# A 16-chunk state-space stage: the loop over its middle chunks written out as straight-line code

## Chip, cores, metric

One Trainium2 chip, one core. The metric is the device time of one execution in microseconds; the kernel before is given as the median of three runs.

## What is computed

Four blocks follow each other on `x` (2 sequences of 4096 tokens, 512 wide), each added to its input: a state-space block (Mamba), a sum of eight 512x512 products, a chunked linear attention, and a routed spline layer. The change touches the first alone. Cut to what matters:

```python
proj = layernorm(x) @ in_proj_w                      # 512 -> 2 x 1024
hidden, gate = split(proj)
u = silu(causal_conv4(hidden) + conv_b)
dt, B, C = split(u @ x_proj_w)                       # 128, 16, 16; each RMS-normed
dt = softplus(dt @ dt_proj_w + dt_proj_b)
s[t] = exp(dt[t] * A) * s[t-1] + dt[t] * u[t] * B[t] # 16 states for each of 1024 channels
y[t] = sum_n s[t, n] * C[t, n] + u[t] * D
x1 = x + (y * silu(gate)) @ out_proj_w
```

## The kernel before

`mamba_block` works in chunks of 512 tokens: `NI` = 8 along a sequence, times two sequences, so `NCH` = 16 chunks, numbered `c = i * BATCH + b`. All five engines run their own instruction lists, written out by hand, and meet on semaphores that only count up. A chunk has `U` = 32 steps; a step `k` takes one group of 128 channels and four of its states:

- TensorE fills the banks `BU` with dt*u*B (`b_product`, line 737, 32 matmuls in 32-row tiles). There is one `BU`, so step `k`+1 may be filled only when the scans of step `k` are done.
- ScalarE writes exp(dt*A) into a ring of four buffers `s` (line 501).
- VectorE runs four scans (line 651), which read `s` and `BU` and write `s`, then keeps the last column as `state` (line 656).
- GpSimd multiplies `s` by C (line 335); `Cb`, C spread over 128 rows, comes by a transfer that SyncE issues (line 219).
- TensorE sums over the states into `Y` (`y_sum`, line 754).

Between these, each engine has its share of side work, placed on fixed steps by tables (`GATE_AT`, `HID_AT`, `OUT_AT` and others): the output projection of the chunk before, the gates of this one, and normalization, projection (line 683), convolution (lines 536 to 544), x-projection and the first dt of the chunk after. So a chunk's list has no seam to the next.

Every engine hands its `body(i, b, c, first, last)` to `periods`, which emits it. Values that a wait compares with are worked out from `c`, for example `wait(dve, dbu_ready, c * U + k + 1)`; `wait` is a helper at line 25, so most waits and what they need stand in the trace under that line. Where `i` is a Python number the value is a constant; where it is the loop's counter, it is an expression in a register, and so are the addresses of the transfers from `x` and to `x1`. The loop of `periods` (line 197) covers `i` = 1 to 6, two chunks to a turn.

Of the kernel before, what the change touches and what calls it, by code (L numbers as in the profile page):

```python
# [58 lines left out]
def mamba_block(nc, x, in_w, chan, xproj_w, dt_w, out_w, eye, tokmask, x1):  # L59

    BATCH, SEQ, HID = x.shape
# [10 lines left out]
    NI = SEQ // T  # L72
    NCH = BATCH * NI
# [7 lines left out]
    with ctx:  # L81
# [110 lines left out]

        def periods(eng, body):

            for b in range(BATCH):
                body(0, b, b, b == 0, False)
            with eng.Fori(1, NI - 1) as i:
                for b in range(BATCH):
                    body(i, b, i * BATCH + b, False, False)
            for b in range(BATCH):  # L200
                body(NI - 1, b, (NI - 1) * BATCH + b, False, b == BATCH - 1)

        @block.sync
        def _(sp):
# [38 lines left out]
            def body(i, b, c, first, last):  # L243
                i_prev, b_prev, c_prev = (i, 0, c - 1) if b else (i - 1, 1, c - 1)
                i_next, b_next = (i + 1, 0) if b else (i, 1)
                for k in range(U):
# [33 lines left out]
                    if k == 29 and not last:  # L280
                        store_bc(steady, c, 1 - b)

            periods(sp, body)
            sp.wait_ge(bc_stored, 16 * NCH)
            for j in range(NT):
# [6 lines left out]
        def _(pool):  # L292
# [28 lines left out]
            def body(i, b, c, first, last):  # L321
                for k in range(U):
# [17 lines left out]
                    if k in (28, 29, 30) and not last:  # L340
                        nq = k - 28
                        wait(pool, dbu_ready, c * U + 26 + 2 * nq)
                        spread_b(c + 1, nq)

            periods(pool, body)

        @block.scalar
        def _(act):
# [93 lines left out]
            def body(i, b, c, first, last):  # L442
# [52 lines left out]
                for k in range(U):  # L495
# [13 lines left out]
                    early(k)  # L509

            periods(act, body)

        @block.vector
# [1377 lines left out]
```

## Time and profile before

| | |
|---|---|
| median of 3 runs | 5543.72 us (5543.46 to 5544.86) |
| the profiled execution | 5545.57 us; its span 5543.6 us |
| TensorE busy | 4955.6 us, 89% of the span |
| VectorE busy | 4611.2 us, 83% |
| GpSimd busy | 3148.7 us, 57% |
| ScalarE busy | 2636.9 us, 48% |
| TensorE's granted clock, mean | 0.958 |

Busy time counts the engine's own work. Register, branch and semaphore instructions are the sequencer's; they are not counted as busy, and where the profile names them the engine has a q behind its name (DVEq). The idle time of an engine is the gap before an instruction, with what ended it.

### The profile page before, as it was taken

Reading aid. Unit: us, or ns where it says so; the run is one execution under the profiler, and the core shown is the slowest. Engines: PE = TensorE matmul, PEld = TensorE weight load, DVE = VectorE, ACT = ScalarE, POOL = GpSimd, SP = SyncE. Lnnn points to the kernel's source line nnn. Section 1 sums busy time; section 2 is a strip of 40 time slices with the busy share of each in tenths; the row PEclk is TensorE's granted clock in tenths of the full one; section 3 lists DMA queues with packets and bytes.
Section 4 is the critical chain, followed back from the end, with each engine's and each line's share of the span. In section 5 each row is a group of like instructions: output and inputs, shape, how many; then the busy total and the mean of one; then the engine's idle time right before and its main releaser. Section 6 shows DMA issues by size and latency. Waiting matters only on the chain. (4 is left out here: it accounts for less than half of the span.)

```text
span 5543.6 us, 108449 instructions
## 1 busy us (share of the span) xinstructions
PE 4955.6 (89%) x41157; PEld 2941.5 (53%) x41157; DVE 4611.2 (83%) x7532; ACT 2636.9 (48%) x4244; POOL 3148.7 (57%) x1611
## 2 busy tenths in 40 slices
PE   6899999999999999999999999974899999999922
PEld 3354444454445444454444444432688888888822
DVE  3988889888898888988889888884688888888888
ACT  3655656556565565655656556551233333333300
POOL 1676766767667676676766767662244444434323
PEclk9999999999999999999999999987899999999955
DMA  2222222212222222222222222223110000101034
GB/s 82 81 96 73 100 79 90 96 73 100 81 89 96 73 100 84 85 97 73 100 85 85 96 73 100 81 88 133 37 31 28 29 29 28 31 26 31 22 124 140
DMA packets 139999, 422.20 MB, mean 76 GB/s; under 512 B 38368, under 2 KB 39904, under 8 KB 106592
## 3 DMA queue, kind: packets, MB, share of 16 engines
q1 hardware_dynamic: 136672, 411.75, 21.1%
q8 instruction: 337, 5.52, 0.4%
q10 hardware_dynamic: 2816, 3.51, 0.2%
q14 instruction: 174, 1.43, 0.1%
HBM read 361.99 MB, written 53.22 MB: 75 GB/s over the span
## 5 line engine op out<-in xcount | busy, mean ns | idle before, releaser
L335 POOL TENSOR_TENSOR s<-s,Cb 128x1024 f32<-128x1024 f32 x1024 | 2395.0, 2360 | 1081.9 <-DVE state L656 1070.4
L651 DVE TENSOR_TENSOR_SCAN s<-s,state,BU 128x512 f32<-128x512 f32 x2048 | 2452.9, 1260 | 423.4 <-PE BU L737 387.1
L501 ACT ACTIVATE s<-dt,ch 128x512 f32<-128x512 f32 x2048 | 1305.6, 712 | 776.3 <-PE Y L754 774.7
L754 PE MATMUL Y<-s,ident 64*64 64x512 f32 x8192 | 1010.7, 609 | 78.5 <-POOL s L335 77.6
L683 PE MATMUL PJ<-xnT,w_in 128*128 128x512 f32 x2048 | 946.9, 606 | 9.0 <-ACT dtuT L367 5.7
L737 PEld LDWEIGHTS BU<-spread,dtuT 32*128 32x128 f32 x16384 | 512.4, 189 | 528.8 <-DVE s L651 403.2
L737 PE MATMUL BU<-spread,dtuT 32*128 32x128 f32 x16384 | 610.9, 286 | 146.4 <-DVE s L651 141.0
L683 PEld LDWEIGHTS PJ<-xnT,w_in 128*128 128x128 f32 x2048 | 370.1, 190 | 479.0 <-issue 424.2
L754 PEld LDWEIGHTS Y<-s,ident 64*64 64x64 f32 x8192 | 279.1, 134 | 572.8 <-issue 535.2
L728 PE MATMUL PJ<-w_out,u 128*128 128x512 f32 x1024 | 471.7, 604 | 8.3 <-ACT xnT L371 6.7
L728 PEld LDWEIGHTS PJ<-w_out,u 128*128 128x128 f32 x1024 | 184.5, 189 | 242.9 <-issue 225.3
L1103 POOL TENSOR_TENSOR x1t<-x1t,bias_b 128x512 f32<-128x512 f32 x64 | 82.8, 1294 | 397.4 <-DVE xa L1286 397.4
L544 DVE SCALAR_TENSOR_TENSOR u<-hid,ch,u 128x512 f32<-128x512 f32 x384 | 287.6, 749 | 19.1
L694 PE MATMUL PJ<-w_xp,u 128*128 128x160 f32 x1024 | 253.0, 404 | 9.6 <-issue 6.5
L694 PEld LDWEIGHTS PJ<-w_xp,u 128*128 128x128 f32 x1024 | 243.1, 329 | 27.2 <-issue 20.8
L1108 POOL TENSOR_TENSOR xf<-xf,gamma_b 128x512 f32<-128x512 f32 x64 | 81.5, 1273 | 305.3 <-DVE xf L1475 305.3
L1484 DVE TENSOR_TENSOR scm<-bank,decay 128x512 f32<-128x512 f32 x256 | 159.0, 684 | 71.1 <-PE bank L1593 71.1
L1554 PE MATMUL bank<-w_high_o,aTs 128*128 128x512 f32 x512 | 179.9, 412 | 0.0
L1116 POOL TENSOR_TENSOR qk_all<-rc,rs 128x512 f32<-128x512 f32 x64 | 82.1, 1283 | 172.1 <-DVE rs L1502 172.1
L367 ACT COPY dtuT<-PJ 128x512 f32<-128x512 f32 x128 | 68.8, 587 | 231.8 <-PE PJ L723 231.8
L1554 PE MATMUL bank<-w_high_f,xaT 128*128 128x512 f32 x512 | 177.1, 407 | 1.5 <-DVE xaT L1291 1.4
L1291 DVE TENSOR_TENSOR xaT<-bank,xaT 128x512 fp32r<-128x512 f32 x64 | 44.2, 691 | 161.2 <-ACT xaT L1158 161.2
(219 smaller groups left out, 7171.7 us busy)
## 6 DMA issues: line engine op xcount, KB each, us to landing
Cb<-bc SPq DMA_DIRECT2D x256, 1024.0 KB, 4.8
res<-in_x SPq DMA_DIRECT2D x64, 256.0 KB, 4.8
x<-res SPq DMA_DIRECT2D x64, 256.0 KB, 5.0
x1t<-x SPq DMA_DIRECT2D x64, 256.0 KB, 2.6
out<-r_t SPq DMA_DIRECT2D x64, 256.0 KB, 2.0
xt<-in_x SPq DMA_DIRECT2D x31, 512.0 KB, 5.7
x_all<-out SPq DMA_DIRECT2D x16, 512.0 KB, 4.2
scm<-out SPq DMA_DIRECT2D x16, 512.0 KB, 4.6
```

The lines of the kernel that those rows point to most:

```text
L335: nc.gpsimd.tensor_tensor(pair, pair, Cb[q % 2][:, 2 * part * T:2 * part * T + 2 * T], ALU.mult).then_inc(z_ready, 1)
L501: nc.scalar.activation(s[k % SLOTS][:, n, :], dt[p % 2][:, gi, :], ACT.Exp, scale=ch[:, 2 * p + gi, 7 + 4 * nq + n:8 + 4 * nq + n]).then_i ...
L544: last_ = nc.vector.scalar_tensor_tensor(out, h_[:, tap:tap + T], ch[:, m, tap:tap + 1], out, ALU.mult, ALU.add)
L651: nc.vector.tensor_tensor_scan(s[k % SLOTS][:, n, :], s[k % SLOTS][:, n, :], BU[:, n::4], state[:, b, k, n:n + 1], ALU.mult, ALU.add).then ...
L683: last_ = nc.tensor.matmul(bank[:], w_in[:, kb, lo:lo + P], xnT[:, kb, :], start=(kb == 0), stop=(kb == KB - 1))
L694: last_ = nc.tensor.matmul(bank[:, tb % 2 * SP_:(tb % 2 + 1) * SP_], by_block(u[slot][:, g, :])[:, tb], w_xp[:, g, :], start=(g == 0), sto ...
L728: last_ = nc.tensor.matmul(bank[:], u[slot][:, g, j * P:(j + 1) * P], w_out[:, g, :], start=(g == 0), stop=(g == G - 1))
L737: last_ = nc.tensor.matmul(BU[:, i * T:(i + 1) * T].rearrange("p (t b n) -> p b t n", b=TB, n=4)[:, tb], dtuT[rows, gi, tb, :], spread[row ...
L754: last_ = nc.tensor.matmul(Y[r][y_rows(r, gi), :], ident[rows, rows], s[(k_even + gi) % SLOTS][rows, n, :], start=False, stop=(n == 3 and ...
L1103: nc.gpsimd.tensor_tensor(x1t[s_][:], x1t[s_][:], bias_b[:], ALU.add).then_inc(S["x1b_ready"], 1)
L1484: nc.vector.tensor_tensor(scm[:, r, :, :].rearrange("p k n -> p (k n)"), bank(f"sc{r}")[:], decay[:, r, :, :].rearrange("p k n -> p (k n)" ...
L1554: last_ = nc.tensor.matmul(b_[:], src[part][:, k, :], wt, start=(k == 0 and i == 0), stop=(k == KB - 1 and i == 2))
```

## The change

`periods` emits each of the 16 chunks in turn with plain numbers; there is no loop in this stage any more. The bodies, their order, buffers, transfers and semaphore counts are as before.

```diff
         def periods(eng, body):
 
-            for b in range(BATCH):
-                body(0, b, b, b == 0, False)
-            with eng.Fori(1, NI - 1) as i:
-                for b in range(BATCH):
-                    body(i, b, i * BATCH + b, False, False)
-            for b in range(BATCH):
-                body(NI - 1, b, (NI - 1) * BATCH + b, False, b == BATCH - 1)
+            for c in range(NCH):
+                body(c // BATCH, c % BATCH, c, c == 0, c == NCH - 1)
```

## Rows read from the trace of the kernel before

**Rows 1.** The page: span, and busy time (share of the span) of each engine.
```profile
span 5543.6 us, 108449 instructions
PE 4955.6 (89%) x41157; PEld 2941.5 (53%) x41157; DVE 4611.2 (83%) x7532; ACT 2636.9 (48%) x4244; POOL 3148.7 (57%) x1611
```

**Rows 2.** The page's costliest groups: count, busy us, mean ns; idle before, releaser.
```profile
L651 DVE TENSOR_TENSOR_SCAN s<-s,state,BU 128x512 f32<-128x512 f32 x2048 | 2452.9, 1260 | 423.4 <-PE BU L737 387.1
...
L737 PE MATMUL BU<-spread,dtuT 32*128 32x128 f32 x16384 | 610.9, 286 | 146.4 <-DVE s L651 141.0
```

**Rows 3.** Waits of the state-space stage, 123 to 3800: us, times, longest.
```profile
PEld BU L737 <- DVE s L651: 403.2, 339, 4.7
DVE s L651 <- PE BU L737: 387.1, 274, 5.7
```

**Rows 4.** Windows, scans alone (length, busy, count): chunks 0 to 3; 13; 14; 2 to 13.
```profile
123.14:352.58 229.44, 153.28 (x128) 0.94 0.19 72
352.58:581.88 229.30, 153.30 (x128) 1.00 0.25 88
581.88:812.06 230.18, 153.29 (x128) 1.00 0.25 88
812.06:1043.28 231.22, 153.29 (x128) 1.00 0.24 88
...
3118.64:3350.72 232.08, 153.31 (x128) 1.00 0.24 87
3350.72:3579.87 229.15, 153.31 (x128) 1.00 0.25 91
581.88:3350.72 2768.84, 1839.61 (x1536) 1.00 0.25 88
```

**Rows 5.** VectorE's timeline, first scan of chunks 1, 3, 4, 6: start, us, [idle].
```profile
352.60 1.28 DVE L651 TENSOR_TENSOR_SCAN s<-s,state,BU 128x512 f32<-128x512 f32 x1 [2.13 <-PE BU L737]
...
812.08 1.28 DVE L651 TENSOR_TENSOR_SCAN s<-s,state,BU 128x512 f32<-128x512 f32 x1 [2.24 <-PE BU L737]
...
1043.30 1.28 DVE L651 TENSOR_TENSOR_SCAN s<-s,state,BU 128x512 f32<-128x512 f32 x1 [3.13 <-PE BU L737]
...
1504.82 1.28 DVE L651 TENSOR_TENSOR_SCAN s<-s,state,BU 128x512 f32<-128x512 f32 x1 [3.24 <-ACT s L501]
```

**Rows 6.** VectorE's timeline, scans of steps 28 and 29, chunks 1 and 4.
```profile
554.97 4.79 DVE L651 TENSOR_TENSOR_SCAN s<-s,state,BU 128x512 f32<-128x512 f32 x4 [0.29 <-PE BU L737]
...
561.06 4.79 DVE L651 TENSOR_TENSOR_SCAN s<-s,state,BU 128x512 f32<-128x512 f32 x4 [1.11 <-PE BU L737]
...
1246.64 4.79 DVE L651 TENSOR_TENSOR_SCAN s<-s,state,BU 128x512 f32<-128x512 f32 x4 [0.30 <-PE BU L737]
...
1252.82 4.79 DVE L651 TENSOR_TENSOR_SCAN s<-s,state,BU 128x512 f32<-128x512 f32 x4 [1.19 <-PE BU L737]
```

**Rows 7.** Line 25, sequencers: ns min/median/max, first to last start us.
```profile
L25 DVEq ALU_OP  x2304: 40/40/52, 581.9 to 3343.1; - x192
```

**Rows 8.** Line 197, the loop's own instructions, sequencers of TensorE and VectorE.
```profile
L197 PEldq COMPARE_BRANCH  x6: 83/3828/4070, 1037.6 to 3346.0; - x6
...
L197 DVEq COMPARE_BRANCH  x6: 55/63/72, 1040.1 to 3348.5; - x6
```

**Rows 9.** TensorE's timeline at the first jump back, end of chunk 3.
```profile
1037.45 3.70 PE L683 MATMUL PJ<-xnT,w_in 128*128 128x512 f32 x8 [0.19 <-ACT dtuT L367]
```

**Rows 10.** Transfers of instructions, chunks 2 to 13, then chunk 1: count, MB.
```profile
q8 instruction: 191, 3.13, 0.4%
...
q8 instruction: 15, 0.25, 0.4%
```

**Rows 11.** VectorE's timeline, step 16 of chunks 1 and 14, the short copy.
```profile
467.41 0.17 DVE L540 COPY hist<-hid 128x3 f32<-128x3 f32 x1 [0.42 <-issue]
...
3465.47 0.17 DVE L540 COPY hist<-hid 128x3 f32<-128x3 f32 x1
```

**Rows 12.** GpSimd's products at line 335: ns min/median/max.
```profile
L335 POOL TENSOR_TENSOR s<-s,Cb x1024: 2335/2359/3337, 128.7 to 3792.4; 128x1024 f32<-128x1024 f32 x171
```

## The prediction

> **What bounds the kernel now.** I read the page first, then the waits of the state-space stage, then this stage cut into its chunks, then single steps of a chunk and the engines' sequencers. [rows 1] give the span, 5543.6 us, and TensorE (PE) and VectorE (DVE) as the two full engines. The stage that the change touches runs from the first scan at 123 us [rows 4] to the last product with C, which starts at 3792.4 us [rows 12], two thirds of the span; what comes before and after it is not edited.
>
> [rows 2] are the two operations that pass the work to and fro: the product that fills the one set of banks `BU` (32 small matmuls to a step, 16384 of them) and the four scans that read it (1260 ns each, 2048 of them, 512 steps). The waits show the ring closed: scans wait for `BU` 387.1 us in all, the weight loads of the next `BU` wait for scans 403.2 us [rows 3]. In other steps PE is still busy with projections when the scans end. So within a chunk no engine alone is the bound: it is the ring of `BU`, scans, `BU`, with PE's side work in between. A delay costs time when it falls on the ring, and nothing when an engine had to wait anyhow.
>
> **What the trace of before already holds.** The first two and the last two of the 16 chunks are written out with constants in the kernel before too; only chunks 2 to 13 are in the loop. The change writes those 12 the way chunks 1 and 14 already stand. So I need no price from elsewhere: I compare chunk with chunk. [rows 4] are windows cut just ahead of each chunk's first scan; each holds 128 scans, so each is one full chunk. Straight: chunk 1 took 229.30 us, chunk 14 took 229.15; mean 229.23. (Chunk 0, 229.44, has other work, as nothing precedes it; chunk 15 prepares none.) In the loop: 230.18 and 231.22 in the first turn, 232.08 for chunk 13; all twelve together 2768.84 us.
>
> **The sum.** Twelve straight chunks: 12 x 229.23 = 2750.7 us. Saved: 2768.84 - 2750.7 = 18.1 us. The profiled execution took 5545.57 us (span 5543.6), so 5545.57 - 18.1 = 5527.4. The median of the three runs is 5543.72, 1.85 us under the profiled run, and the trace shows what that is: one GpSimd product of 1024 took 3337 ns where the middle one takes 2359 [rows 12], and I place it in chunk 13, which took 232.08 us where chunks that don't jump back take 230.18 [rows 4], 1.9 us more. So against the median only 18.1 - 1.9 = 16.2 us are to be had: 5543.72 - 16.2 = 5527.5. Both ways agree.
>
> **The change part by part.** I check that sum by where the time sits.
>
> *The register arithmetic goes.* A wait whose value depends on the loop's counter needs an instruction of the sequencer ahead of it. DVE runs 2304 of them at this one line, 12 x 192, or six to a step [rows 7]. In front of the first scan one stands behind the wait for `BU`, on the ring. In step 28, where DVE waits for PE, the next step's scans start 6.09 us after this step's in chunk 1 and 6.18 in chunk 4; the idle time before them is 1.11 against 1.19 [rows 6]. So it is 0.09 us per step in which the ring alone sets the pace, and nothing in steps where PE is late. A loop chunk without a jump behind it costs 230.18 - 229.23 = 0.95 us more, some ten steps' worth; twelve chunks, 11.4 us.
>
> *The jump back goes.* Six turns of the loop, five jumps. DVE's idle time before a chunk's first scan is 2.13 us in chunk 1, 2.24 in an odd loop chunk (no jump before it), but 3.13 and 3.24 after a jump [rows 5]: 0.9 to 1.0 us for each, 4.7 us for five. The jump itself takes DVE 63 ns, but PE 3828 ns at the median [rows 8]. Most of that is covered: PE's sequencer runs ahead, and at the first jump, at 1037.6 us, eight projection matmuls of 3.70 us in all have just begun [rows 9]. Without that cover a jump would cost the whole 3.8 us, five of them 19. With the jump gone, what is late next is the ring itself, which sets the 2.1 us in chunk 1 too. Sum of the parts: 11.4 + 4.7 + the one slow product of 1.9 = 18.0, against 18.1 above.
> The Trainium skill (Advanced Engine Details and Errata, section Control Flow Timing) gives about 108 ns for a compare-and-branch; by that the five jumps would be an estimated 0.5 us, and the sum 4.2 us less. The rows here measure more; the Trainium skill (Runtime: NRT & Kernel Launch, section Instruction fetch mechanics) says that a taken branch whose target is not in the two blocks at hand has to fetch it first, which agrees with PE's row.
>
> *Instructions to be fetched.* Longer code could cost more fetching. It does not here: the loop's code is fetched again in each turn already, 191 blocks of 16 KB for PE in the twelve loop chunks, 15.9 a chunk, against 15 in straight chunk 1 [rows 10]. Straight code fetches no more, and in order.
>
> *A pause in straight code.* In one step of chunk 1 DVE stood idle 0.42 us before a three-column copy with no releaser; the same copy in chunk 14 has no gap long enough to be printed [rows 11]. I take it for the end of a block of instructions that falls on a spot where DVE's sequencer is not ahead; no row proves it. Its places will differ in each new chunk. The bounds: none exposed, 229.30 - 0.42 = 228.88 a chunk, twelve of them 2746.6, which is 4.2 us less than the sum and gives 5523.3; two more exposed in every chunk, 12 x 2 x 0.42 = 10.1 us more, 5537.6. I keep the mean of chunks 1 and 14, which holds such pauses as they come.
> The Trainium skill (Runtime: NRT & Kernel Launch, section Instruction fetch mechanics) calls the crossing of a block mostly hidden; by that alone the time would be an estimated 5523. The row with its 0.42 us shows one that is not.
>
> *The queues.* SyncE's dynamic addresses become constants; its transfers keep order and size. GpSimd, ScalarE and SyncE lose register instructions off the ring. No wait is added, no transfer moved.
>
> **The rivals.**
> 1. *The gain is mostly eaten by pauses, or part of it was not the loop's* (no change that can be measured). If each new chunk shows one to two more exposed pauses of 0.42 us, 5.0 to 10.1 us come back: 5532.5 to 5537.6. Or the 0.95 us of a loop chunk belongs to the middle of the run rather than to registers, and only the jumps' 4.7 us go: 5539. Against the second: straight chunks 1 and 14 stand on either side of the loop and agree to 0.15 us. Or the jumps' and registers' time is all hidden and nothing changes: 5544; the step of 6.09 against 6.18 speaks against it. Chance 0.09 together.
> 2. *Straight code starves* (slower). Place: PE's block ends, 15 a chunk, 180 in the twelve. Price: what one unready block cost on the path at a jump, about 0.95 us. From 17 exposed blocks on the gain is gone, from 29 on the kernel is over 0.2% slower; with all 180 exposed, 171 us come on top: 5699. Against it: chunks 1 and 14 cross as many blocks each and show nothing of the kind. Chance 0.04.
> 3. *More than the sum*, below 5523: would need the pauses gone and a further gain, for which no row speaks; 0.04, inside the faster share.
>
> **How the numbers follow.** The forecast, 5527.5 us, 0.29% below the median, has 0.83; with rival 3 the kernel is faster by over 0.2% with 0.87. A fifth of a per cent, 11.1 us, is about what a measurement of this kernel can tell from no change; that bound is at 5532.6. No change 0.09, slower 0.04. The range, 5523 to 5535 us, takes in no pause at all and nearly two more in each chunk, and leaves out some 15 in 100.
>
> **What would show it.** Chunks 2 to 13 each between 228.9 and 229.9 us between first scans; step 28 at 6.09 in all of them; idle time before a chunk's first scan 2.1 us everywhere; none of the register operations left at that line in this stage; PE's blocks 15 a chunk. Wrong would be chunks of 230 us without the register operations (then the 0.95 us was something else), or gaps on PE or DVE at intervals of a block.

## The result

The changed kernel takes 5522.82 us at the median of 6 runs (5521.26 to 5526.21); the kernel before has 5544.29 over its 6 runs by then (5542.91 to 5549.34). The ratio is 0.9961, 95% interval [0.9948, 0.9974]: faster by 0.39%, or 21.5 us. The forecast was 5527.5, with 5523 to 5535 as its range; the direction and the places were right, the gain was 16.2 us forecast and some 5 us more measured, and the time lies 0.2 us below the range.

The page of the changed kernel, its span and busy time. It is 22.8 us shorter than the span of before, and no engine is busy for longer or shorter by over 3 us [rows 1]: what went is waiting.
```profile
span 5520.8 us, 103524 instructions
PE 4953.4 (90%) x41157; PEld 2942.6 (53%) x41157; DVE 4610.7 (84%) x7532; ACT 2637.8 (48%) x4244; POOL 3148.9 (57%) x1611
```

The same windows as in [rows 4], from first scan to first scan (length, VectorE's busy time in scans, their count): chunks 1, 2, 3, 8 and 14, then chunks 2 to 13 in one.
```profile
351.21:580.41 229.20, 153.28 (x128) 1.00 0.25 88
580.41:809.85 229.44, 153.28 (x128) 1.00 0.25 88
809.85:1038.69 228.84, 153.29 (x128) 1.00 0.24 89
1954.07:2183.24 229.17, 153.30 (x128) 1.00 0.26 88
3327.96:3556.79 228.83, 153.30 (x128) 1.00 0.26 91
580.41:3327.96 2747.55, 1839.55 (x1536) 1.00 0.25 88
```
The twelve chunks went from 2768.84 to 2747.55 us, so 21.3 of the 22.8 us came from where the loop was. But they take 228.96 us on the mean, not 229.23: most stand at 228.84, four at 229.0 to 229.4.

VectorE's timeline: first scans of chunks 1 and 4, and the scans of steps 28 and 29 in chunk 4. The idle time before the first scan of chunk 4 was 3.13 us [rows 5] and is 2.13; from step 28 to 29 it is 6.09 us, as in chunk 1 before, and not 6.18 [rows 6].
```profile
351.23 1.28 DVE L646 TENSOR_TENSOR_SCAN s<-s,state,BU 128x512 f32<-128x512 f32 x1 [2.15 <-PE BU L732]
1038.71 1.28 DVE L646 TENSOR_TENSOR_SCAN s<-s,state,BU 128x512 f32<-128x512 f32 x1 [2.13 <-PE BU L732]
...
1240.70 4.79 DVE L646 TENSOR_TENSOR_SCAN s<-s,state,BU 128x512 f32<-128x512 f32 x4 [0.29 <-PE BU L732]
...
1246.79 1.28 DVE L646 TENSOR_TENSOR_SCAN s<-s,state,BU 128x512 f32<-128x512 f32 x1 [1.10 <-PE BU L732]
```

VectorE's row at line 25. The 2304 register operations of [rows 7] are gone; only plain waits are left.
```profile
L25 DVEq EVENT_SEMAPHORE  x828: 21/21/2564, 5.9 to 5244.5; - x166
```
TensorE's transfers of instructions over chunks 2 to 13 (count, MB): 180 blocks where the loop fetched 191 [rows 10].
```profile
q8 instruction: 180, 2.95, 0.4%
```

Where a chunk is longer than 228.84 us, single steps of it are. VectorE's timeline around the short copy in step 20 of chunk 2, then of chunk 3:
```profile
726.32 0.18 DVE L531 COPY hid<-hist 128x3 f32<-128x3 f32 x1
726.94 0.17 DVE L535 COPY hist<-hid 128x3 f32<-128x3 f32 x1 [0.44 <-ACT hid L377]
...
955.52 0.18 DVE L531 COPY hid<-hist 128x3 f32<-128x3 f32 x1
955.78 0.17 DVE L535 COPY hist<-hid 128x3 f32<-128x3 f32 x1
```
From copy to copy it is 0.62 us in chunk 2 and 0.26 in chunk 3. ScalarE is named as the releaser, but its copy into `hid` had ended at 726.59, 0.35 us before this one began. What the pause is was the open question; counting gave an idea. If VectorE's instructions are numbered from 1 along the trace, its sequencer's included, this copy follows number 63 of a run of 128, and so does the one in step 16 of chunk 1 in [rows 11]. A straight chunk has 324 such instructions, so its 128-ends move by 68 from chunk to chunk. There are 30 ends in chunks 2 to 13, and every net loss over 0.2 us but one stands at one:

| chunk | steps with an end | longer steps, us |
|---|---|---|
| 1 | 3, 16, 27 | 16: 0.35 |
| 2 | 10, 20 | 10: 0.23; 20: 0.38 |
| 8 | 8, 18 | 18: 0.35 |
| 11 | 13, 22 | 22: 0.36, given back in 23 |
| 12 | 5, 17, 30 | 17: 0.35 |
| 13 | 12, 21 | 3: 0.29, not at an end, 0.13 given back in 5 |
| 3 to 7, 9, 10 | 19 ends | none over 0.2 |

Of these 30 ends, eight fall between two scans, and none of the eight costs anything. The four that cost for good stand among the short copies, the convolutions and the drains (instructions that do no work of their own).

The loop's own chunks hold such pauses too. VectorE's timeline in the kernel before, the same copy in step 20 of chunk 2, then of chunk 3:
```profile
728.26 0.17 DVE L536 COPY hid<-hist 128x3 f32<-128x3 f32 x1
728.93 0.17 DVE L540 COPY hist<-hid 128x3 f32<-128x3 f32 x1 [0.50 <-ACT hid L382]
...
958.94 0.18 DVE L536 COPY hid<-hist 128x3 f32<-128x3 f32 x1
959.26 0.17 DVE L540 COPY hist<-hid 128x3 f32<-128x3 f32 x1
```
A turn of the loop runs 1024 = 8 x 128 VectorE instructions, so the ends stand at the same places in every turn: one at this copy in each even chunk, one at that of step 14 in each odd chunk. Step 20 takes 7.83 to 7.86 us in the even loop chunks and 7.48 to 7.49 in the odd ones; step 14 takes 7.47 to 7.48 and 7.81 to 7.84. So each of the twelve loop chunks holds a pause of 0.35 us, 4.2 us in all, where the straight list keeps 1.3 us for good. No run moved the loop's own ends; this is read from the steps.

### The profile page after: what moved, and what is told of

Its sections match the earlier page's. It is cut to its first block and busy times, and to the rows that moved or that the text cites. A ratio compares the mean times of both kernels' runs of the same rounds, so it can differ in the third digit from the quotient of the medians.

```text
span 5520.8 us, 103524 instructions
## 1 busy us (share of the span) xinstructions
PE 4953.4 (90%) x41157; PEld 2942.6 (53%) x41157; DVE 4610.7 (84%) x7532; ACT 2637.8 (48%) x4244; POOL 3148.9 (57%) x1611
## 5 line engine op out<-in xcount | busy, mean ns | idle before, releaser
L362 ACT COPY dtuT<-PJ 128x512 f32<-128x512 f32 x128 | 68.9, 588 | 229.0 <-PE PJ L718 229.0
```

## The experiments

Two theories stood against each other for what the loop cost. Mine: register operations on VectorE's side of the ring, plus 0.95 us for a jump. The rivals: that jumps are all of it, or that each engine's registers count alike. For the missing 3 us: pauses at the ends of VectorE's blocks of 128 instructions, against chance or transfers.

**The kernel before, once more** (no edit).

> The kernel before once more, for a second profile. If the long GpSimd product of 3.3 us in chunk 13 was a chance of that one execution, chunk 13 takes about 230.2 us here and chunks 2 to 13 about 2766.9 us; if it belongs to the kernel, chunk 13 takes about 232.1 again and the twelve 2768.8. It also shows how far the stretches outside the loop (before the first scan 123.2 us, chunk 15 209.9, after the last scan 1753.8) differ between two executions of one kernel.

Windows of chunks 13, 15 and 2 to 13:
```profile
3118.70:3348.78 230.08, 153.31 (x128) 1.00 0.25 88
3577.93:3789.27 211.34, 153.37 (x128) 0.88 0.23 84
581.54:3348.78 2767.24, 1839.61 (x1536) 1.00 0.24 88
```
The long product was a chance of one execution: chunk 13 takes 230.08 us. The loop's twelve chunks are worth 2767.2 us, so the change saves 2767.2 - 2747.5 = 19.7 us there. Chunk 15 took 209.91 us the first time and 211.34 now; outside the loop two executions of one kernel differ by one to two microseconds.

**All twelve chunks inside a loop of one turn.**
```diff
-            with eng.Fori(1, NI - 1) as i:
-                for b in range(BATCH):
-                    body(i, b, i * BATCH + b, False, False)
+            with eng.Fori(0, 1) as z:
+                for n in range(1, NI - 1):
+                    i = z + n
+                    for b in range(BATCH):
+                        body(i, b, i * BATCH + b, False, False)
```

> The twelve middle chunks are written out one behind the other, but inside a loop of a single turn, so that every wait and address still goes through a register and nothing jumps back. Theory (register arithmetic some 1.2 us a chunk, jumps 0.95 us each): about 230.2 us in every one of chunks 2 to 13, 2762 us in all, and idle time of 2.24 us before each first scan. Rival 'only the jumps cost': 229 us a chunk, 2748 in all. Rival 'the length of straight code costs': above 2767.

VectorE's instructions of the loop's line and of line 25:
```profile
L197 DVEq COMPARE_BRANCH  x1: 55/55/55, 3324.2 to 3324.2; - x1
...
L25 DVEq EVENT_SEMAPHORE  x828: 21/21/2565, 6.0 to 5242.9; - x166
```
The window of chunks 2 to 13:
```profile
578.69:3326.39 2747.70, 1839.64 (x1536) 1.00 0.24 88
```
This missed, and not as a verdict on the rival: the trace has the one branch but no register operation at line 25 in VectorE's list. With a single turn the counter has one value only, and constants stand in its place. So it is a second straight kernel (2747.7 us, 5519.68 us in one run) and says nothing on registers. From chunk 2 on its ends fall one instruction earlier in the code than the changed kernel's, and while step 10 of chunk 2 keeps its pause, the others stand elsewhere: step 15 of chunk 3, step 14 of 7 and step 21 of 13 are 0.35 us longer, all at ends; one step of chunk 7, 0.28 us longer, is not at one.

**Three turns of four chunks.**
```diff
+            with eng.Fori(0, (NI - 2) // 2) as z:
+                for n in range(2):
+                    i = z * 2 + (n + 1)
+                    for b in range(BATCH):
+                        body(i, b, i * BATCH + b, False, False)
```

> The loop has three turns of four chunks instead of six of two: two jumps instead of five, registers as before. Theory (0.95 us a jump): three jumps less save 2.85 us, so 2766.9 - 2.9 = 2764.0 us for chunks 2 to 13, and idle time over 3 us only before chunks 6 and 10. If a jump costs nothing on the path, 2766.9; if jumps are all of the loop's cost (19.4 / 5 = 3.9 us each), 2755.3.

Windows of chunk 3, which jumped before and now doesn't, of chunks 5 and 9, which do, and of chunks 2 to 13:
```profile
810.25:1040.62 230.37, 153.27 (x128) 1.00 0.24 88
1270.78:1502.88 232.10, 153.30 (x128) 1.00 0.24 88
2193.31:2424.58 231.27, 153.31 (x128) 1.00 0.25 88
580.04:3345.52 2765.48, 1839.63 (x1536) 1.00 0.25 88
```
Chunks without a jump keep their 230.1 to 230.4 us, so jumps are not the cause of that; the two that are left cost about 1.1 and 1.9 us. The sum, 2765.5 us, is 1.5 above what I expected and 10 above what 'only the jumps' asks for. The jumps are the small part.

**VectorE alone straight, and all but VectorE straight.** `periods` emits the straight list for the one kind of engine and the loop for the other; the semaphores count the same in both.
```diff
+            if eng is nc.vector:            # the other kernel: if eng is not nc.vector
+                for c in range(NCH):
+                    body(c // BATCH, c % BATCH, c, c == 0, c == NCH - 1)
+            else:
...
```

> VectorE alone gets the straight list; the other four engines keep loop and registers. Theory (registers cost where they stand ahead of VectorE's first scan and in its convolution steps, so nearly all of the register part is VectorE's; at a jump TensorE is late by some 0.5 us and ScalarE too): chunks without a jump behind them 228.9 to 229.2 us, with one 0.5 to 0.9 more, chunks 2 to 13 about 2751 us. Rival (every engine's registers count about alike): about 2757 to 2763.

> The reverse: VectorE keeps loop and registers, the other four are straight. Theory: chunks without a jump about 230.1 us as in the kernel before, and 0.9 more with one, since VectorE's own list arrives last; chunks 2 to 13 about 2765 us, so nearly none of the gain. Rival (every engine counts alike): about 2751 to 2757.

VectorE straight: windows of chunks 6 (no jump behind it), 5 (one), and 2 to 13.
```profile
1496.75:1725.26 228.51, 153.28 (x128) 1.00 0.26 89
1266.79:1496.75 229.96, 153.27 (x128) 1.00 0.25 88
580.21:3328.93 2748.72, 1839.33 (x1536) 1.00 0.25 88
```
Its timeline, the first scan of chunk 6:
```profile
1496.77 1.28 DVE L655 TENSOR_TENSOR_SCAN s<-s,state,BU 128x512 f32<-128x512 f32 x1 [3.02 <-PE BU L741]
```
All but VectorE straight: windows of chunks 2, 4, and 2 to 13.
```profile
579.85:810.40 230.55, 153.27 (x128) 1.00 0.25 88
1041.82:1273.99 232.17, 153.27 (x128) 0.99 0.24 87
579.85:3355.30 2775.45, 1839.35 (x1536) 1.00 0.25 88
```
Without the loop in VectorE's list alone, 18.5 of the 19.7 us are saved, though TensorE, ScalarE, GpSimd and SyncE still run all their register operations. The idle time before the first scan behind a jump is still 0.3 to 0.9 us longer, since TensorE's list is now the late one (up to 3.02 us of idle time until `BU` came). The pauses come in chunks 2, 8, 11 and 12 in the steps of the table, as in the changed kernel, though only VectorE's list is the same. With the loop left to VectorE alone, nothing is saved: chunks 2 to 13 take 8.2 us more than in the kernel before, where nearly the same was expected. (The whole time of its one run, 5548.47 us, lies within what 14 runs of the kernel before took, 5542.88 to 5549.24.) So 'each engine alike' is out.

VectorE's list carries registers, jumps and block ends at once, and no run takes away the registers alone. By the second profile of before, the five chunks with a jump take 4.8 us more than five without, and pauses fell from 4.2 to 1.3 us. That leaves 12.0 of the 19.7 us, 1.0 us a chunk, for the registers: a remainder, not a measurement.

Over half of the 8.2 us is a thing of its own. TensorE's timeline in step 1 of chunk 4:
```profile
1042.66 1.95 PE L758 MATMUL Y<-s,ident 64*64 64x512 f32 x16
1046.69 1.18 PE L741 MATMUL BU<-spread,dtuT 32*128 32x128 f32 x32 [2.08 <-DVE s L655]
1047.80 3.58 PE L758 MATMUL Y<-s,ident 64*64 64x512 f32 x16
```
A window of that stretch (of the last three numbers the first is the granted clock; DMA share and GB/s follow):
```profile
1049.00:1051.00 2.00, 2.00 (x12) 0.25 (x4) 2.00 (x3) 0.00 (x0) 2.00 (x2) 0.50 0.00 0
```
TensorE, itself no longer held up by a jump, waited 2.08 us for VectorE, which was; then its granted clock stood at 0.50 (1.2 GHz) for a stretch of 3.4 us, and sixteen matmuls took 3.58 us in place of 1.95. That came three times in the twelve chunks (4, 8 and 10), 1.6 us each, 4.9 us. In chunk 12 TensorE idled 2.02 us at the same place and its clock stayed at 1.00; that the idle time is what brings the clock down is not shown. The other 3.3 us stay unexplained.

**Moving VectorE's block ends.** 68 drains at the start of VectorE's list, where it waits for input.
```diff
             dve.wait_ge(consts_ready, 2)
+            for _ in range(68):
+                dve.drain()
```

> The changed kernel with 68 empty instructions (drains) on VectorE at its very start, where it waits for the first input. A straight chunk has 324 VectorE instructions, 68 over 2 x 128; so if the pauses of 0.23 to 0.36 us sit where VectorE's list crosses the end of a block of 128, each chunk behaves as the next one did: chunk 1 about 229.45 (pauses in steps 10 and 20), 2 about 228.84, 7 about 229.18 (step 18), 8 about 228.83, 11 about 229.17 (step 17), 12 about 228.85 or the 229.0 of chunk 13. Rival 'pauses come from transfers or from other engines': they stay in chunks 1, 2, 8 and 12. Rival 'chance': they are at new places without this order. The time is the same within 1 us.

Windows of chunks 1, 2, 5 and 6:
```profile
353.72:583.20 229.48, 153.31 (x128) 1.00 0.24 88
583.20:812.04 228.84, 153.32 (x128) 1.00 0.25 88
1269.76:1498.97 229.21, 153.31 (x128) 1.00 0.25 88
1498.97:1728.17 229.20, 153.30 (x128) 1.00 0.25 88
```
Half a hit. The pauses of chunk 2 came one chunk earlier, in steps 10 and 20 of chunk 1, and chunk 2 lost them. Those of chunks 8 and 12 did not come to 7 and 11; there were new ones in chunks 5 (step 19) and 6 (step 14). The count says why: the list had grown by 67 and not by 68 (all 68 drains are there, but the wait ahead of them is no longer an instruction of its own), so each end fell one instruction later in the code than planned, and all four pauses stand at ends again. One instruction decides whether an end costs 0.35 us or nothing.

**The same ends in every chunk.** 60 idle semaphore increments at step 25, where VectorE waits, make a chunk 384 = 3 x 128 instructions long; 8 or 56 drains at the start choose the place.
```diff
+            for _ in range(8):              # the other kernel: 56
+                dve.drain()
...
                 for k in range(U):
+                    if k == 25:
+                        for _ in range(60):
+                            dve.sem_inc(filler, 1)
                     wait(dve, dbu_ready, c * U + k + 1)
```

> Straight-line code; VectorE's list gets 60 idle semaphore increments in each chunk, at step 25 where VectorE waits for 4 us anyhow, so that a chunk has 384 = 3 x 128 instructions and every chunk crosses its blocks' ends at the same places; 8 drains at the start put these places in steps 10 and 20, where the chunks with such ends lost 0.31 and 0.32 us. Theory (a pause is a block's end of VectorE's list at an exposed place): each of chunks 1 to 14 about 229.46 us, chunks 2 to 13 about 2753.5 us. Rival (pauses come by chance or from transfers): about 229.0 us on the mean as in the changed kernel, 2747.5, with pauses here and there. Rival (the 60 instructions themselves cost): more than 229.5, with step 24 or 25 longer.

> The same with 56 drains at the start: block ends in steps 4 and 17 of every chunk, where no chunk so far lost anything. Theory: every chunk 1 to 14 about 228.83 us, no step longer than its median by over 0.1 us, chunks 2 to 13 about 2746.0 us, 7.5 us under the kernel with ends in steps 10 and 20; in time some 5520 to 5522 us against 5528 to 5530. Rival (chance or transfers): the two take the same within 1 us.

Ends in steps 10, 20 and 27: windows of chunks 2 and 2 to 13.
```profile
579.89:809.41 229.52, 153.27 (x128) 1.00 0.25 88
579.89:3333.44 2753.55, 1839.43 (x1536) 1.00 0.25 88
```
Ends in steps 4, 17 and 24: the same.
```profile
581.59:810.43 228.84, 153.28 (x128) 1.00 0.25 88
581.59:3327.70 2746.11, 1839.38 (x1536) 1.00 0.25 88
```
2753.55 us against 2753.5 expected, 2746.11 against 2746.0, with nothing changed between the two but 48 drains at the start. In the first kernel steps 10 and 20 are 0.31 us longer than in the second in every one of chunks 1 to 14. The medians are 5534.54 us (10 runs) and 5526.29 (5 runs), 8.3 us apart for 7.4 in chunks 2 to 13. That settles the pauses of the straight list. (The expectation says that no chunk had lost time in step 17; chunk 12 had, at an end seven instructions further on in that step.) In absolute time both missed by some 5 us: the fillers are not hidden in chunk 15, which prepares no next chunk (218.54 and 215.79 us against 211.71 in the changed kernel), and I had priced them there at nothing.

**The changed kernel with good ends, beside the changed kernel itself.** Fillers in all chunks but the last; the 55 at the start stand ahead of the first convolution.
```diff
+            for _ in range(55):
+                dve.sem_inc(filler, 1)
             for m in range(G):
                 conv(ahead, m, 0, 0, 0)
...
+                    if k == 25 and not last:
+                        for _ in range(60):
+                            dve.sem_inc(filler, 1)
```

> The changed kernel with 60 idle increments at step 25 of every chunk but the last, and 55 ahead of the first convolution, where VectorE waits for TensorE: block ends in steps 4 and 17 as in ends_4_17, without that kernel's cost at the start and in the last chunk. Theory: chunks 1 to 14 about 228.84 us each, chunks 2 to 13 2746.1 us, so 1.5 us under the changed kernel's 2747.55; in time at most 2 us less than the changed kernel, which a measurement can hardly tell. Rival (the changed kernel's pauses were chance): chunks 2 to 13 about 2747.5.

> The changed kernel once more, on the same chip as the run beside it: the block ends stand where they stood, so the pauses come in the same chunks and steps (1: step 16; 2: 10 and 20; 8: 18; 11: 22; 12: 17), chunks 2 to 13 2747.5 us. If the pauses were chance, they are elsewhere. What differs between its two profiles outside the chunks is chance of an execution: the first scan's start and chunk 15.

Good ends: windows of chunks 15 and 2 to 13.
```profile
3553.14:3763.36 210.22, 153.37 (x128) 0.88 0.25 85
578.09:3324.28 2746.19, 1839.55 (x1536) 1.00 0.25 88
```
The changed kernel again: windows of chunks 2, 8, 12 and 2 to 13.
```profile
581.15:810.62 229.47, 153.31 (x128) 1.00 0.24 88
1954.86:2184.06 229.20, 153.30 (x128) 1.00 0.26 88
2870.59:3099.79 229.20, 153.28 (x128) 1.00 0.24 88
581.15:3328.63 2747.48, 1839.56 (x1536) 1.00 0.25 88
```
The changed kernel's pauses came again in the same chunks and steps; they belong to the list, not to chance. Only chunk 13's lone 0.29 us did not come back. The kernel with good ends runs at 5519.67 us (5517.54 to 5520.06), the changed one on the same chip at 5523.63 (5521.31 to 5525.24), five runs each, and against the kernel before 0.9953 [0.9939, 0.9967] and 0.9960 [0.9947, 0.9974]. The two intervals overlap widely. 1.3 of the 4.0 us between the medians is what the profiles differ by in chunks 2 to 13; the larger rest (chunks 0 and 1, the start, chunk 15) shows in one profile of each, and I don't claim it.

## Why the prediction was right in part, and where it failed

- *Chunk compared with chunk; only the loop's chunks change*: right. 19.7 us came from chunks 2 to 13 (against the second profile of before), 0.3 from chunk 14.
- *The one slow product belongs to the execution*: right; chunk 13 took 230.08 us the second time.
- *A jump costs 0.95 us on the path*: about right, 0.7 to 1.9 where it was left. But I read the 63 ns of VectorE's branch as the whole of its jump. VectorE's instructions of the loop's line at the first jump, in the kernel before:
```profile
L197 DVEq COMPARE_BRANCH  x1: 63/63/63, 1040.1 to 1040.1; - x1
L197 DVEq FUSED_REGOPS  x1: 80/80/80, 1043.1 to 1043.1; - x1
```
VectorE's next instruction comes 2.97 us behind the branch, and the scan at 1043.30 right behind that; the `BU` it needed was full at 1042.82. So VectorE's own list is last, and TensorE's little ahead of it.
- *Register operations cost 0.95 us a chunk, on VectorE's side*: the side is right, VectorE's list alone gives 18.5 of 19.7 us. The size came out near the 1.0 us that is left for registers, by luck: I took a loop chunk with one pause less straight chunks with one pause each. It is not ten steps of 0.09 us either: steps 0, 28 and 29 show that, but step 10 shows 0.22. That the parts add up to the sum proves little, since both use the same 229.23.
- *The price of a straight chunk, 229.23 us*: **this is the step that failed.** I wrote that the mean of chunks 1 and 14 "holds such pauses as they come". It does not. Of 14 straight chunks in the changed kernel four keep such a loss; the two chunks I could see each had one. I saw that of chunk 1 (step 16) and took chunk 14 for clean because the same copy was clean there; its own pause stood in step 10, 7.75 us against 7.47 in chunk 1. So 0.27 us too much in each of twelve chunks, 3.2 us, and the lower bound, 228.88 a chunk, was nearly the truth: 228.96. What the sum left out is that the loop's chunks had one pause each: pauses were taken from pauses, and their going, 2.9 us, was not in the gain. That only four were left is the luck of where the new ends fell. I had named the cause as the end of a block and did not count instructions in the one trace I had, where both ends stand 6400 = 50 x 128 instructions apart.
The Trainium skill (Runtime: NRT & Kernel Launch, section Instruction fetch mechanics) calls the crossing of a 16 KiB boundary mostly hidden. Put to the ends counted here, four of 30 in chunks 2 to 13 cost time for good, so the trace agrees, and the estimated 5523 worked out by that rule was nearer than my sum.
- *The rest*: the gain was 5.3 us more than forecast, and 3.2 of it is that term. Of the other 2.1, 0.3 is in the loop's chunks of before (2767.2 in the second profile against 2768.84 - 1.9), 0.3 in chunk 14, 0.6 in the median of before, which stood at 5543.72 in three runs and 5544.29 in six; some 0.9 no row places. With a bound that left nothing for such differences, a range that ended at 5523.0 was drawn too close to its own lower sum of 5523.3.
- *The rivals*: straight code does not starve; TensorE fetched 180 blocks in the twelve chunks, and no step is longer by over 0.2 us but those of the table. The rival of more pauses had the sign wrong: there were fewer. The rival that I gave 0.04, a time below 5523, is where the time came out, by 0.2 us: most pauses gone, and a little more beside, as it says.

## What to carry to other kernels

Where a kernel holds the changed form already in its first and last turns, that is the best price there is; but two samples are two samples: look for what is particular to each of them, step by step, before taking a mean. A loop's cost here was not the 63 ns of the branch but what stood between a wait and the work behind it on the one engine that the ring waits for: register operations, the gap behind each jump, and block ends that the loop put at the same bad places in every turn. Writing out VectorE's list alone gives nearly all of the gain.

## What was not expected of the hardware

- VectorE's list costs 0.23 to 0.38 us at some of its 128-instruction ends, always the same ones; a single instruction more ahead of it can change which ends cost. Across a whole stage the choice of these places was worth 2753.55 - 2746.11 = 7.4 us.
- Writing out four engines' lists of five made chunks 2 to 13 longer by 8.2 us. In 4.9 us of it TensorE, idle for some 2.07 us behind the one engine that still jumped, was granted 0.50 of its clock right after and lost 1.6 us, three times. In the changed kernel the granted clock is 1.00 from chunk 1 to chunk 14; it is 0.94 on the mean in chunk 0 and 0.87 in chunk 15, where TensorE has no next chunk to prepare.
